# A decoder kernel: keys held in two column orders, and the small work of the attention loop placed in other steps

**Trace summary.** How to read it: one execution, slowest core, us unless ns; L and a number is a source line. 1 busy time by engine, 2 the same in 40 slices (tenths; PEclk the granted TensorE clock), 3 DMA queues, 4 the chain that set the end, 5 groups by cost and what they waited for, 6 DMA issues and landing times.

```text
span 1217.6 us, 21728 instructions
## 1 busy us (share of the span) xinstructions
PE 1057.8 (87%) x6421; PEld 731.2 (60%) x6429; DVE 879.0 (72%) x2458; ACT 648.3 (53%) x1978; POOL 332.7 (27%) x528
## 2 busy tenths in 40 slices
PE   7778887899989679899999999998998999987495
PEld 5544445666666445566666656666666566665384
DVE  6867673777788757958778778678577687764285
ACT  2767773555555416555565565465455554741262
POOL 3343221111222212313223133132232232112355
PEclk7968997999999879899999999999999999999598
DMA  9610001111121005000000000000000000001631
GB/s 282 240 35 2 0 1 53 53 54 52 52 62 59 1 1 154 1 13 1 2 14 1 5 10 1 14 1 1 15 0 1 13 1 0 14 1 53 226 106 34
DMA packets 38876, 49.59 MB, mean 41 GB/s; under 512 B 5110, under 2 KB 29564, under 8 KB 38528
## 3 DMA queue, kind: packets, MB, share of 16 engines
q1 hardware_dynamic: 36160, 44.16, 12.1%
q0 software_dynamic: 2304, 4.24, 1.0%
q10 hardware_dynamic: 320, 0.15, 0.1%
HBM read 32.70 MB, written 14.78 MB: 39 GB/s over the span
## 4 chain that ended last, share of the span: by engine, by line
PE 43%; DVE 10%; issue 6%; ACT 3%; POOL 1%; SPq 0%; DVEq 0%; DMA 0%; ACTq 0%; POOLq 0%
PE PS L1823 38%; DVE arena L845 1%; PE PS L2213 1%; DVE arena L821 1%; PE PS L2190 1%; DVE arena L857 1%; ACT arena L1665 1%; DVE arena L831 1%; DVE arena L827 1%; PE PS L2421 1%; POOL out_dram L1406 1%; SPq L1181 0%; DVE small L879 0%; ACT arena L1674 0%; DVE early L754 0%
## 5 line engine op out<-in xcount | busy, mean ns | idle before, releaser
L1823 PE MATMUL PS<-early,arena 128*32 128x128 f32 (+6 forms) x920 | 120.4, 358 | 45.6 <-DVE early L711 23.7
L1823 PE MATMUL PS<-EW,arena 128*128 128x128 f32 (+4 forms) x640 | 134.4, 341 | 18.7 <-DVE small L845 11.3
L1823 PE MATMUL PS<-wq,EW 128*128 128x512 f32 x256 | 127.2, 620 | 13.0 <-DVE arena L821 12.8
L1320 POOL TENSOR_SCALAR small<-small 128x4 f32<-128x4 f32 x64 | 19.1, 299 | 427.5 <-ACT mask L1658 235.9
L1823 PEld LDWEIGHTS PS<-EW,arena 128*128 128x128 f32 x640 | 99.5, 193 | 49.6 <-issue 23.5
L845 DVE CUSTOM_DVE_ANT_0 arena<-PS,kmask 128x128 f32<-128x128 f32 (+3 forms) x256 | 92.3, 389 | 42.0 <-PE PS L1823 33.4
L1823 PEld LDWEIGHTS PS<-early,arena 128*32 128x32 f32 (+4 forms) x928 | 61.5, 120 | 99.1 <-issue 38.0
L1674 ACT ACTIVATE arena<-arena,small 128x128 f32<-128x128 f32 (+3 forms) x256 | 119.5, 471 | 1.8 <-DVE small L850 1.6
L1665 ACT ACTIVATE arena<-PS 128x512 f32<-128x512 f32 x64 | 38.3, 598 | 153.1 <-PE PS L2190 153.1
L1823 PE MATMUL PS<-wo,early 128*128 128x256 f32 x512 | 113.3, 379 | 2.5 <-DVE sinT L898 1.7
L1823 PEld LDWEIGHTS PS<-wo,early 128*128 128x128 f32 x512 | 97.1, 190 | 16.4 <-DVE sinT L898 2.2
(11 more groups left out here) (340 smaller groups left out, 2433.6 us busy)
## 6 DMA issues: line engine op xcount, KB each, us to landing
EW<-in_masksT_dram SPq DMA_DIRECT2D x32, 256.0 KB, 3.5
tokens_dram<-EW SPq DMA_DIRECT2D x1, 4160.0 KB, 16.0
arena<-tokens_dram SPq DMA_DIRECT2D x16, 260.0 KB, 3.0
results_dram<-EW SPq DMA_DIRECT2D x32, 128.0 KB, 3.2
EW<-results_dram SPq DMA_DIRECT2D x4, 1024.0 KB
X<-in_x_dram SPq DMA_DIRECT2D x8, 256.0 KB, 4.0
wq<-in_wq_dram SPq DMA_DIRECT2D x1, 2048.0 KB, 11.0
wo<-in_wo_dram SPq DMA_DIRECT2D x1, 2048.0 KB, 18.4
```

Of the source, the lines that this page charges most:

```text
L1823: return pe.matmul(dst, lhs, rhs, start=first, stop=last)
```

**Timings so far.**

- median of 3 runs: 1216.26 us (1215.15 to 1218.1)
- profiled execution, its own time: 1219.57 us
- its span: 1217.6 us
- busy share of the span: TensorE 87%, VectorE 72%, ScalarE 53%, GpSimd 27%
- 700 to 760 us: TensorE / VectorE / ScalarE busy: 56.29 / 49.55 / 34.84 us, granted clock 1.00
- 500 to 560 us: the same: 58.83 / 44.20 / 34.29 us, granted clock 0.97
- first DMA of each batch (L1164), in order: 533.87, 614.77, 697.48, 781.73, 866.60, 951.14, 1035.81 us
- VectorE, rotation of key block 2 (L745 to L757) in the chain: 750.81 to 752.9 us
- VectorE, statistics of the tokens (L879, L883) in the chain: 743.10 to 744.17 us

**Computes.**

```python
# 16 query heads of 128, 4 key heads; 64 context keys ahead of 256 causal keys
q = rms_norm((x @ wq).reshape(B, L, 16, 128), q_norm_w)
k = rms_norm((x @ wk).reshape(B, L, 4, 128), k_norm_w)
k_ctx = rms_norm((h_ctx_kv @ wk_ctx).reshape(B, T, 4, 128), k_norm_w)
q = q * cos + rotate_half(q) * sin
k = k * cos + rotate_half(k) * sin
scores = einsum('blhd,bmhd->bhlm', q, [k_ctx, k]) * scale + mask
out = softmax(scores) @ [v_ctx, v]
x = x + out @ wo
# router: logits = layernorm(x) @ router_w.T; top-1 expert and its weight
```

**Change tried.** Turned keys lay in one array, context first, then the 256 keys. Tile 3 needs its last 64 keys first, and made its scores in two products. Now there are two arrays (one for j = 0, and a pair for j = 1), each with a copy of its last 64 keys in front; every tile takes one product, and only of columns that it sees (`SEEN`), 64 columns fewer in a step. ScalarE makes 7 copies of keys in a batch in place of 3. The rotation of key block 2 on VectorE goes from step 5 to step 7, its turn on TensorE and its copies to step 1 of the next batch. The token statistics go from step 4 to 7, the choice of the expert from step 6 to 7, and the norm of the tokens from step 5 to step 0 of the next batch.

```diff
+SEEN = ((96, 128, 160, 192), (224, 256, 288, 320))
-        eKT = cut(3072, (2, XG, KEYS), F32, spare)
+        eK0 = cut(3072, (XG, 2 * P), F32, spare)
+        eK1 = [cut(4096, (XG, 3 * P), F32, spare), cut(1024, (XG, 3 * P), F32, spare)]
...
 # VectorE, hybrid()
+                    if i == 5 and routed:
+                        copy_logits(b - 2, 7)
...
                         if former:
                             hybrid_finish(b - 1, 1)
+                            if nxt[0] != HYBRID:
+                                token_stats(b - 1)
+                    if i == 1 and routed:
+                        keep_scales(b - 2)
+                    if i == 6 and nxt[0] != HYBRID:
+                        keep_scales(b - 1)
+                    if i == 7:
+                        if nxt[0] == HYBRID:
+                            turn_key(nxt[1], 2)
+                        if former and nxt[0] == HYBRID:
                             token_stats(b - 1)
-                    if i == 5 and nxt[0] == HYBRID:
-                        turn_key(nxt[1], 2)
-                    if i == 5 and routed:
-                        copy_logits(b - 2, 7)
-                    if i == 6 and former:
-                        keep_scales(b - 1)
-                    if i == 6 and routed:
-                        choose(b - 2)
-                    if i == 7:
                         if routed:
+                            choose(b - 2)
+                        if nxt[0] == HYBRID:
+                            hybrid_finish(b, 0)
+                            if routed:
+                                keep_weight(b - 2)
+                        else:
                             keep_weight(b - 2)
-                        hybrid_finish(b, 0) if nxt[0] == HYBRID else hybrid_last(b)
+                            hybrid_last(b)
...
 # GpSimd, hybrid()
-                    if i == 5 and former:
+                    if i == (7 if more else 5) and former:
                         token_scales(b - 1)
...
 # ScalarE, turned_keys()
-                act.activation(eKT[:, par, :, start:start + n],
-                               PS[:, at, 0:XG * n].rearrange("p (g n) -> p g n", g=XG), ACT.Copy).then_inc(e_kc, 1)
+                src = PS[:, at, 0:XG * n].rearrange("p (g n) -> p g n", g=XG)
+                first = HALF + T + (k - 1) * P if k else HALF
+                if k < 2:
+                    act.activation(eK0[:, :, first:first + n], src, ACT.Copy)
+                if k == 1:
+                    act.activation(eK0[:, :, 0:HALF], src[:, :, HALF:P], ACT.Copy)
+                if k == 2:
+                    act.activation(eK1[par][:, :, 0:HALF], src[:, :, HALF:P], ACT.Copy)
+                act.activation(eK1[par][:, :, first:first + n], src, ACT.Copy).then_inc(e_kc, 1)
...
 # ScalarE, hybrid()
                     if i == 6 and more:
-                        turned_keys(nxt[1], 1 - par, 2)
+                        turned_keys(nxt[1], 1 - par, 1)
                     exps(u, i)
...
+                    if i == 7 and routed:
+                        weights(b - 2)
...
-                    if i == 7 and routed:
-                        weights(b - 2)
...
-                    if i == 5 and more:
-                        turned_keys(nxt[1], 1 - par, 1)
+                    if i == 1 and former:
+                        turned_keys(b, par, 2, 7)
                     if further[2]:
                         turned_query(u + 2)
-                    if i == 5 and former:
+                    if i == 0 and routed:
+                        token_norm(b - 2)
+                    if i == 5 and not more:
                         token_norm(b - 1)
...
 # TensorE, scores()
-                    full = WIDTHS[j][0]
-                    if t == GH - 1:
-                        product(PS[:, 4, 0:HALF], eQT[:, t * P:(t + 1) * P], eKT[:, par, g, full:full + HALF])
-                        product(PS[:, 4, HALF:HALF + full], eQT[:, t * P:(t + 1) * P], eKT[:, par, g, 0:full]).then_inc(e_s, 1)
-                    else:
-                        product(PS[:, 3 + t % 2, 0:WIDTHS[j][t]], eQT[:, t * P:(t + 1) * P],
-                                eKT[:, par, g, 0:WIDTHS[j][t]]).then_inc(e_s, 1)
+                    first = 0 if t == GH - 1 else HALF
+                    keys_of = eK1[par] if j else eK0
+                    product(PS[:, 3 + t % 2, 0:SEEN[j][t]], eQT[:, t * P:(t + 1) * P],
+                            keys_of[:, g, first:first + SEEN[j][t]]).then_inc(e_s, 1)
...
 # TensorE, hybrid()
                     if i == 6 and more:
-                        turn_keys(nxt[1], 2)
+                        turn_keys(nxt[1], 1)
...
+                    if i == 1 and former:
+                        turn_keys(b, 2, 7)
...
-                    if i == 5 and more:
-                        pe.wait_ge(e_kc, 3 * b + 4)
-                        turn_keys(nxt[1], 1)
```

More of the change, by code:

```diff
@@ L371, in decoder_kernel @@
         mXN = causal[:, :, :]; mXT = XT[:, :, :]
-        fill = cut(2048, (DW,), F32, spare)
+        fill = cut(2560, (DW,), F32, spare)
         m_st = cut(0, (J, 6), F32, small); mMV = cut(12, (J, 2), F32, small)
@@ L1610, in turned_keys @@
                 n = P if k else T
-                start = T + (k - 1) * P if k else 0
                 act.wait_ge(e_kt, 3 * b + k + 1)
-                act.activation(eKT[:, par, :, start:start + n],
-                               PS[:, at, 0:XG * n].rearrange("p (g n) -> p g n", g=XG), ACT.Copy).then_inc(e_kc, 1)
+                src = PS[:, at, 0:XG * n].rearrange("p (g n) -> p g n", g=XG)
[7 more added lines that the diff above has]
+                act.activation(eK1[par][:, :, first:first + n], src, ACT.Copy).then_inc(e_kc, 1)
             def context(b):
@@ L2310, in hybrid @@
                         keys(nxt[1], 1 - par, 1)
+                    if i == 2 and former:
+                        pe.wait_ge(e_kc, 3 * b + 3)
                     if i == 2 and routed:
@@ L2339, in hybrid @@
                         if i == 5 and more:
+                            pe.wait_ge(e_kc, 3 * b + 4)
+                        if i == 6 and more:
                             pe.wait_ge(e_kc, 3 * b + 5)
-                        if i == 6 and more:
-                            pe.wait_ge(e_kc, 3 * b + 6)
                         if i == 7:
```

**Outcome.** Faster: a run takes 2.5% less time than it did.

The changed kernel took 1184.65 us (median of 4 runs, 1184.35 to 1187.17) against 1215.7 us before: ratio 0.9751, 95% interval 0.9725 to 0.9777, so 31.05 us less. The profiled execution took 1187.17 us with a span of 1184.3 us, 33.3 us shorter than that of before. The first of the scatters that follow the loop begins at 1085.7 us instead of 1113.9, so 28.2 us of it are the loop's. The other 5.1 us lie in the expert layer behind it, which the change does not touch: from the first scatter to the end the trace of before has 103.7 us, the trace after and the seven traces of the experiments 98.6 to 100.7. Whether other runs of before have them too, no trace shows.

What follows compares the result with a forecast made beforehand. TensorE was taken to set the loop's pace, idling mostly for VectorE in a batch's late steps. Waits returned (19 us) plus scores (14) less copies (4) gave 29 us, so 1187 us, range 1176 to 1203.

Steps and rivals of the forecast that it cites:

- 19 us of TensorE's waits for VectorE back: Late steps of a batch: some 2.8 of 3.3 us of TensorE's waits for VectorE return, 19 us over seven batches.
- 14 us less work in the scores: Scores on TensorE: fewer instructions and columns save 0.22 us in a step, 14 us in 64 steps.
- 4 us for the added copies: Four more ScalarE copies in a batch, 0.4 to 0.6 us each, cost about 4 us in all.
- Room under the output product: Step 7: TensorE spends 7 us on the output product, and VectorE has room for the moved work.
- the rotation of the key block: VectorE's key rotation, counted at 2.1 us, leaves the steps where VectorE is late for step 7.
- The way to a slower kernel that the forecast named: Step 7's stacked work holds up VectorE and ScalarE: 5 us more in six batches, 1217 or 1222 us; slower 0.03.
- The last two tiles: Last two score tiles on TensorE: 1.20 us for six instructions, 640 columns becomes 1.0 us for four, 608 columns.
- the price of the copies in step 1: Step 1: added ScalarE copies between the raw key's copy and the query's cost 0.5 us a batch.
- Those in step 6: Step 6: added ScalarE copies delay the exponentials by 0.9 us, with slack in part.

Runs made afterwards that it cites:

- the new places only: The change's new places of the work, with keys in one array, three copies a batch and the scores of before, against the kernel before: 1193.23 us, ratio 0.982.

**Why the prediction was right.**

The forecast was 1187 us, from 1176 to 1203, and 1184.65 us was measured: 31 us saved where 29 were forecast. Its sum was: 19 us of TensorE's waits for VectorE back, 14 us less work in the scores, and against them 4 us for the added copies.

- **The main cause.** VectorE and ScalarE were late in steps 5 to 7 of a batch, and the change takes work of theirs out of steps 4 to 6 and puts it under the output product of step 7 or into the next batch. With only this part of the change the kernel took 1193.23 us, 22.2 us less than before (16 to 28 by the interval). Step 5 fell from 9.85 to 7.20 us in it, and TensorE's waits for the rotation, the maxima and the logits from 22.8 to 4.4 us in the loop. With the whole change step 5 took 6.97 us and these waits 4.6 us: 18.2 us back, where 19 were forecast. Against them stand 2.8 us more of waits for ScalarE.
- **Room under the output product.** The forecast held that some 5 us of moved VectorE work fit into step 7. They do, though the rotation of the key block was counted at 2.1 us, without its fourth operation, and takes 2.7 us (750.72 to 753.46 us before). The moved work took 5.4 us in all, VectorE was done at 760.8 us and stood idle for 1.66 us until the product came. The way to a slower kernel that the forecast named did not happen.
- **The scores and the copies.** Forecast as 14 less 4, so 10 us. The key arrays and the scores gave 8.6 us beyond the new places, by medians that are uncertain by some us; no run measures the 14 and the 4 apart. The last two tiles went from 1.20 to 1.03 us, as forecast (1.0). But in step 7 they take 0.79 us before and after, from their start to the query's turn, since something else sets the pace there. In step 1 the score's gain goes into a longer wait for ScalarE's copy of the raw key (0.33 to 0.50 us). So the gain is not the same in all 64 steps.
- **The step that missed: the price of the copies in step 1.** It was put at 0.5 us a batch. ScalarE's two copies run while TensorE turns the query and transposes, and the query's copy begins 0.77 us after the start of that turn, as before. They cost nothing there. Those in step 6 were forecast to delay the exponentials by 0.9 us: VectorE now waits 0.69 us for the exponentials and TensorE 0.46 us behind it. With the new places only, so without the added copies, VectorE has no such wait and TensorE's is 0.32 us, so the copies of step 6 cost TensorE about 0.14 us there.
- **What the sum hid.** The terms were added as if each stood by itself. They do not. The key arrays and the narrow scores alone, in the old order of work, made the kernel 3.3 us slower (1218.71 us), where the forecast would have given 10 us. With all of the change but the router's work, 1214.61 us: 30 of 31 us were lost. With all but the key's rotation, 1203.19 us: 18.5 lost. The three parts taken back one at a time cost 8.6, 30.0 and 18.5 us, 57 in all, nearly twice the gain of the whole.
- **Why they do not add.** Two reasons, both in the traces. First, a step is as long as its latest engine: with one late piece of work left in steps 5 or 6, TensorE waits there and what was taken off elsewhere is lost in that wait. The token norm alone put back, with its statistics in step 4, cost 15.0 us: in the batch read, steps 4 and 5 were longer by 0.94 us with VectorE's statistics, and steps 6 and 7 by 1.08 us, where ScalarE waited 1.2 us for GpSimd and took 1.1 us for the norm ahead of the key copies and the exponentials, on which VectorE waited 1.77 us (0.69 with the whole change). The choice of the expert alone, back in step 6, cost 13.4 us. Second, TensorE's clock: right behind some of the longer waits its granted clock fell from 1.00 to 0.50, from 2.4 to 1.2 GHz, for some 3 to 4 us, once for 6 to 7. From 504 us on neither the kernel before nor the changed one has such a fall in its trace, but TensorE lost 6.9 us with the key arrays alone, 8.4 us with all of the change but the router's work, and 5.2 us with the choice alone put back. Less work for TensorE in a step that waits went with more of this: with 64 more score columns in every step the key arrays alone took 1215.25 us instead of 1218.71, at a mean granted clock of 0.950 instead of 0.946 over ten runs of each.

The Trainium skill says in TensorE: Matmul & The Clock Gate, under What's actually happening, that a clock gate sets the rate of the array by how busy it has been recently, at one of two levels. The traces here agree: 0.50 and 1.00 are the levels seen. With the key arrays alone the clock fell after a stretch in which TensorE was busy for 1.89 of 3.50 us; in the kernel before, it did not after 2.40 of 3.50. How often it falls can't be read ahead from such a pair: the same two waits (0.54 and 1.07 us), again with TensorE busy for 1.89 of 3.50 us, ended at 935.8 and 937.8 us in the same trace with no fall behind them.

What stays open: what makes one fall of the clock come and another not; and the gap between 28.2 us, which the traces show in the loop, and the 31 us of the medians. In the profiled run of before the layer behind the loop took 3.0 us or more longer than in any other trace, and one trace for each kernel can't tell how often it does.

**What to carry to other kernels.**

In a loop of steps that overlap, price work by the step it stands in: small work moved under the longest step of the limiting engine was free here (VectorE still stood idle for 1.66 us there), while 1 us of it on a helper engine in a full step cost 1 us or more in each round (2.7 us of rotation cost 18.5 us over seven batches). Do the moves together with the savings, and test a part by taking it out of the whole as well as alone, since here the key arrays with the narrow scores brought 8.6 us on top of the new places and a loss of 3.3 us alone. When a change that takes work off TensorE makes a kernel slower, look at the granted clock right behind its waits before blaming what was added.

**What the runs showed of the hardware.**

- TensorE's granted clock fell to 0.50 although it was far from idle: busy for 1.89 of 3.50 us ahead of the fall, in the kernel with the key arrays alone. Over the fall four instructions of 512 columns took 2.8 us and, with the choice of the expert alone put back, 3.35 us from start to start, against 1.82 at the full clock.
- A fall was seen in some batches of a kernel and not in others with the same waits, and the loss is of the order of what the change of a part was worth: up to 6.9 us in the loop in a kernel that was 3.3 us slower than before.
- Taking 32 columns off a product of float32 saves by the columns only where they are many: first tiles of 256 and 256 columns went from 0.96 to 0.92 us as 224 and 256, and first tiles of 128 and 128 took 0.54 us as 96 and 128 too. The product that was dropped, with its two loads, is the larger part of the 0.17 us in the last two tiles: at full widths these took 1.20 us with it and 1.07 us without it.
